# Where TensorE loads the next quad's register values in the edge stages of a graph network

**Trace summary.** The page is one execution under the profiler, slowest core; times in us unless marked ns, Lnnn a source line. Parts: engine busy times, 40 slices in busy tenths (PEclk is TensorE's granted clock), DMA queues, the critical chain, the costliest instruction groups (busy, mean ns, idle before and its releaser), DMA issues.

```text
span 4403.6 us, 89979 instructions
## 1 busy us (share of the span) xinstructions
PE 3602.7 (82%) x18554; PEld 2254.1 (51%) x18662; DVE 3417.2 (78%) x13249; ACT 2212.5 (50%) x4608; POOL 2982.9 (68%) x3411
## 2 busy tenths in 40 slices
PE   4674999997789998778999999995787774787776
PEld 1221444786235555335989889882334441334443
DVE  8996654567665777645989889898888888879888
ACT  0000367432257888344666666662366551466666
POOL 3764643677776998775666666665766776758787
PEclk6877999998999999999999999997999997999998
DMA  3334577786357886445555555542577773677775
GB/s 86 96 90 74 170 218 267 255 281 195 96 179 262 267 263 212 134 153 185 163 162 172 158 161 173 159 131 78 165 246 231 232 225 107 186 241 247 227 235 186
DMA packets 536159, 810.98 MB, mean 184 GB/s; under 512 B 129245, under 2 KB 184005, under 8 KB 535709
## 3 DMA queue, kind: packets, MB, share of 16 engines
q1 hardware_dynamic: 318844, 532.13, 38.4%
q10 hardware_dynamic: 162769, 169.41, 11.4%
q0 software_dynamic: 54096, 104.47, 8.8%
HBM read 493.49 MB, written 311.41 MB: 183 GB/s over the span
## 4 chain that ended last, share of the span: by engine, by line
PE 45%; DVE 18%; POOL 13%; issue 12%; DVEq 6%; DMA 4%; ACT 1%; POOLq 1%; ACTq 0%; SPq 0%
PE ps L1554 14%; POOL got L719 5%; DVEq L68 5%; DVE stat L1122 5%; PE ps L1719 4%; POOL records_by_dst L669 4%; PE ps L1700 4%; PE ps L1701 4%; DVE hit L1071 3%; PE ps L1679 2%; PE ps L1710 2%; PE ps L1621 2%; PE ps L1620 2%; PE ps L1680 2%; POOL x2T L734 2%
## 5 line engine op out<-in xcount | busy, mean ns | idle before, releaser
L754 POOL TENSOR_TENSOR rstd<-vare,neg_half 128x4 f32<-128x4 f32 x686 | 710.3, 1035 | 418.5 <-DVE vare L1135 417.5
L1554 PE MATMUL ps<-hit,got 128*128 128x512 bf16 x1148 | 458.1, 399 | 247.9 <-DVE hit L1071 134.2
L1316 ACT ACTIVATE evac<-ps 128x512 f32<-128x512 f32 x392 | 234.1, 597 | 687.8 <-PE ps L1554 670.1
L1554 PE MATMUL ps<-hit,rest 128*128 128x512 bf16 x1148 | 458.6, 400 | 97.6 <-DVE hit L1071 96.6
L719 POOL DMA_INDIRECT got<-nodes_l,sorted_by_dst x392 | 395.4, 1009 | 162.7 <-issue 109.8
L1554 PE MATMUL ps<-hit,tail 128*128 128x512 bf16 x1148 | 455.6, 397 | 1.3
L1163 DVE TENSOR_TENSOR nT<-sums,ps 128x512 f32<-128x512 f32 x392 | 268.8, 686 | 216.1 <-PE ps L1599 156.3
L1554 PEld LDWEIGHTS ps<-hit,got 128*128 x1172 | 118.5, 101 | 589.8 <-issue 493.6
L1301 ACT ACTIVATE ps<-zeros 128x512 f32<-128x512 f32 x588 | 344.3, 598 | 28.4 <-SPq L428 10.1
L719 POOL DMA_INDIRECT got_pair<-in_x,sorted_by_dst x196 | 200.6, 1023 | 196.8 <-PE ps L1554 125.1
L1338 ACT ACTIVATE aff<-ps,shift,rstd 128x128 f32<-128x128 f32 x784 | 291.3, 449 | 22.1 <-POOL shift L757 22.1
(11 more groups left out here) (276 smaller groups left out, 10171.2 us busy)
## 6 DMA issues: line engine op xcount, KB each, us to landing
nodes_l<-xout SPq DMA_DIRECT2D x196, 256.0 KB, 3.0
xin<-nodes_l SPq DMA_DIRECT2D x196, 256.0 KB, 2.7
sums<-sums_l SPq DMA_DIRECT2D x196, 256.0 KB, 2.8
sums_l0a<-evac_pair ACTq DMA_DIRECT2D x98, 256.0 KB
sums_l<-evac_pair ACTq DMA_DIRECT2D x98, 256.0 KB
sums<-sums_l0a SPq DMA_DIRECT2D x98, 256.0 KB
sums_l0b<-evac ACTq DMA_DIRECT2D x98, 256.0 KB
sums<-sums_l0b SPq DMA_DIRECT2D x98, 256.0 KB
```

The costliest lines, as they stand in the source:

```text
L754: pool.tensor_tensor(rstd[:, n, at, :], vare[:, n, at, :], neg_half[:, :], ALU.pow)\
L1316: act.activation(w.evac[h][:, slot, :], ps[:, BANKS * h + g % BANKS, :], ACT.Copy).then_inc(s["out"].sem, 1)
L1554: last = pe.matmul(into, part.rearrange("p a d -> p (a d)"), w.hit[:, i % w.hits, :], start=False, stop=False, skip_group_check=True)
```

**Old kernel.**

- time, median of 3 runs: 4401.66 us (4397.45 to 4402.17)
- profiled execution: its time, its span: 4405.4 us, 4403.6 us
- granted TensorE clock, mean: 0.937
- TensorE matmuls busy: 3602.7 us (82%)
- VectorE, ScalarE, GpSimd busy: 3417.2, 2212.5, 2982.9 us
- edge matmuls (L1554) in the chain that ended last: 14% of the span
- idle before edge matmuls `ps<-hit,got` / `ps<-hit,rest`: 247.9 / 97.6 us
- GpSimd gathers from nodes_l, 392 of them: mean: 1009 ns

**Task.**

```python
# L0, twice (stages l0a, l0b); l0a also sums edge_attr for L2
msg = x[src] * ew[:, None]
agg = segment_sum(msg, dst, num_segments=n) + x
# L1 (stage l1)
msg_sum = segment_sum(x[col], row, num_segments=n)     # the product with W_msg follows the sum
# L3, twice (stages l3a, l3b)
h_ref = x[src] - 2.0 * dot * rel[etype]
out = segment_sum(h_ref, tgt, num_segments=n)
```

**Modification.** After the second step of a quad (`j == 1`) the sequencer loads the next quad's 8 slot and bank numbers, into other registers than those in use; after the third step (`j == 2`) of every second quad it loads the 4 wait values. Before, both came after the fourth step. The names are switched at the end of the quad. Nothing else is changed.

```diff
@@ -1564,10 +1564,11 @@
                     pe.wait_ge(s["zero"].sem, clear & 127)
                     for j in range(min(K, STEPS - K * q)):
                         products(K * q + j, of[j], of[K + j])
-                    if q + 1 < FOURS:
-                        of = numbers(step_tab, q + 1, 0, 2 * K)
-                        if q % 2:
+                        if j == 1 and q + 1 < FOURS:
+                            next_of = numbers(step_tab, q + 1, 0, 2 * K)
+                        if j == 2 and q % 2 and q + 1 < FOURS:
                             waits = waits_of(q + 1)
+                    of = next_of
                 if name == "l0b":
                     keys_of_tiles("src")
```

**Effect.** Run time stayed within half a per cent, up by 0.19%.

The changed kernel took 4411.03 us (median of 23 runs, 4405.65 to 4417.33), the kernel before 4402.17 us (median of 23, 4394.78 to 4410.81). The ratio is 1.0019, with a 95% interval of 1.0013 to 1.0026: 8.9 us slower.

The account below looks back on a forecast made before the run. In the four later edge stages the sequencer's issue plus loads (3.3 us per quad), above the array's 2.59 us, was taken as the limit. 4401.7 + 6 us of longer GpSimd waits = 4407 us, range 4375 to 4428.

Parts of the forecast that it names:

- The loads stop the sequencer: Four later edge stages: loads block the sequencer; moved to mid-quad they take the same time, so the quad period stays.
- The way to the other side: Four later edge stages: loads don't block until a value is used; 45 us go, 4357 us; faster by over 0.2%: 0.24.
- The first stage: First edge stage, 24 matmuls per quad: the array never starves, register loads are already hidden, so nothing was expected.
- quads that wait for data: Four later edge stages: such quads lose the cover for their loads; their last two steps end 0.4 to 0.9 us later.
- The sum: Whole kernel: 4401.7 us plus 6 us for 12 GpSimd waits at 0.5 us, giving 4407 us.
- the 12: Four later edge stages: of GpSimd's 88 waits for steps, 12 were taken to grow by 0.5 us, 6 us in all.
- The likeliest outcome: Whole kernel: time within 0.2% of before, chance 0.42.
- slower by over 0.2%: Whole kernel: time more than 0.2% above before, chance 0.34.

**Why the prediction was right.**

**The loads stop the sequencer, so moving them saves nothing: right.** The prediction read from the gaps between quads (groups of four steps) that a load blocks, and that issue plus loads, not the array's 2.59 us, is the length of a quad in the four stages with three matmuls per step. The trace after shows it: the 8-value load takes 592 ns and the next register operation of the sequencer comes only behind it, though the values it needs were loaded a quad earlier; none of the trace's 555 loads has one inside; successive quads start 2.84 and 3.49 us apart, against 2.81 and 3.47 before. With the 8-value load simply done twice at the quad's end the kernel took 4528.23 us, 126.5 more, some 25 of them in the first stage. The way to the other side, loads that overlap the issue of matmuls (4357 us), did not happen.

**The main cause of the 8.9 us: the steps behind the load end later, and nothing ends earlier for it.** The third step is 0.5 us late, the fourth 0.4 us with one load and 1.0 us with two. GpSimd, which refills the ring of message rows when counted steps have ended, waited for edge matmuls 91.7 us in 120 waits, where it had waited 80.6 us in 88. What shows that it is the place: the same loads put after the first step of a quad cost 13.0 us and after the third 5.4 us, in one series of runs, in which the slowest run with the loads after the third step (4410.16 us) was faster than the fastest with them after the first (4411.29 us); the change itself, with loads after the second and third, lies between at 8.9 us. The second set of registers by itself cost nothing that can be measured: with it in all stages, and the loads moved in the first stage alone, the ratio was 1.0002. Run one by one, the numbers after the second step cost 10.2 us, the wait values after the third 1.1 us by the medians, 4.4 us by the ratio. With the 8-value load doubled, the middle of the quad cost some 19 us more than its end (ratios 1.0328 and 1.0285).

**The first stage: right.** The prediction expected nothing where each step has six matmuls. With 24 per quad the array needs 5.18 us per quad and the sequencer less. The change in that stage alone gave a ratio of 1.0002 (0.9993 to 1.0011). The slack is thin: with one more 8-value load per quad that stage grew from 394.9 to 419.8 us.

**Which quads lose: perhaps put too narrowly.** The prediction laid the loss on quads that wait for data, because their loads used to be done behind the matmuls, ahead of the wait. The trace shows late third and fourth steps in quads that follow one another without such a wait as well. Which of the two kinds the 8.9 us come from, no run separates.

**The size: in range, the term too small, and luck in it.** The sum was 12 waits of GpSimd at 0.5 us, 6 us; the 12 was chosen, not read from a row. Its waits grew by 11.1 us and 32 in number, and the kernel by 8.9 us where the sum had 6. The likeliest outcome, within 0.2%, came true at 1.0019, but the interval reaches 1.0026: slower by over 0.2% was nearly as good a call.

**One reading that was off.** From quads 2.81 and 3.47 us apart the prediction put the 4-value load at 0.4 to 0.6 us. The difference is 0.66 us, and the 4-value load of that quad took 621 ns, but its median is 334 ns: one quad with a long load was taken for the usual one. Nothing in the sum hangs on it.

**What stays open.** How late steps reach the end of the kernel is argued, not shown. GpSimd's waits are higher in the executions profiled where at least four of the eight steps of two quads stand behind a load (by 11 to 18 us); with both loads after the third step they were as before (80.8 us), but that execution took 4403.12 us, less than the one profiled before (4405.4), and so may not show the 5.4 us that the medians lost. The table loads themselves added up to 7.0 us more after the change (259.5 against 252.5 us). They can't be the whole cause, for with both loads after the third step the sum was as before and 5.4 us were lost; but a part of the 8.9 us may be theirs. Last, with doubled loads, placing them after the first step cost no more than in the middle (ratios 1.0323 and 1.0328), though more steps are late; in the middle the loads were also 14 us longer in sum, which may have made up for it. A kernel with the loads behind the quad's waits, where all four steps would be late, was not tried.

**What to carry to other kernels.**

Before register loads are moved "into the shadow" of an engine's work, find out whether the sequencer stops for them: look for its next record after the load, and compare its time per unit of work (issue plus loads) with the array's. If the sequencer is the longer one, a place in the middle hides nothing; the best of the places tried here is behind the last instruction that others wait for, just ahead of the engine's own wait. Fewer or shorter loads should help more: one more 8-value load per quad cost 126.5 us. The gain from leaving loads out was not measured.

**What the runs showed of the hardware.**

- Filling registers from a table in SBUF took 592 ns for eight values and 333 to 335 ns for four, at the median; from these two an estimate of about 65 ns per further value. TensorE's sequencer issued nothing meanwhile (no register operation inside any of 555 loads), even though no instruction of the next steps needed the values.
- The same loads sometimes lasted much longer: up to 1607 ns for eight values in the kernel after, up to 1744 ns in the first stage with doubled loads. What stretches them was not found; with the wait values alone moved, 8-value loads at an unmoved place added up to 198.8 us instead of 187.8.
- The first stage's slack was smaller than the medians say. One more load of 0.59 us per quad made GpSimd wait 148.5 us instead of 125.1 there, where 0.7 us had looked free.
